# Sorted top-k lists folded one by one between the rounds, token ids in a table of their own, and slot sums on TensorE

### What does this kernel compute?

```python
x = x + tanh(g_xattn[0]) * cross_attention(layernorm(x), ctx_1024, ctx_1024, mask, Wq, Wk, Wv, Wo)
xf = layernorm(x).reshape(-1, 256)                 # 4096 tokens
vals, idx = top_k((xf @ Wr.T).T, 128)              # per expert, 48 of them
w = softmax(vals, axis=-1)
xg = xf[idx]
h = gelu(einsum('ecd,esdm->ecsm', xg, W1) + b1[:, None], approximate=False)
y = (einsum('ecsm,esmk->ecsk', h, W2) + b2[:, None]).reshape(48, 128, 256) * w[..., None]
x = x + tanh(g_ffn[0]) * zeros_like(xf).at[idx.reshape(-1)].add(y.reshape(-1, 256))
```

### What was edited?

The seven lists before the last are folded one after the other into a running best 128 (`fold`, 15 VectorE instructions for each of six lists), in the steps from k = 18 on, in the last steps and in the last round. In each round FIND_INDEX8 stands right after MATCH_REPLACE8 instead of a round later. GpSimd adds the list's base when it files places, so that `ids` holds token ids; they are stored in `idtab` list by list. The ids of the first six experts are gathered from `idtab`; `meta` for them is gathered later. The per-list slot terms are added up by matmuls into one PSUM bank in place of a VectorE reduction and an addition.

```diff
-META = 9
-AHEAD = 6
-LEAD = 3
+META = 7
+EARLY = 5
+JUMP = 6
...
+FIRST = 6
+FOLD = 1 + 2 * SORT
...
+            def store_ids(g):
+                sp.wait_ge(s["filed"], 2 * LT * (g + 1) + 4)
+                rows = idtab.rearrange("(e b u h c) w -> b h u e (c w)", e=E, b=B, u=2, h=GB)[g // GB][g % GB]
+                for half in range(2):
+                    sp.dma_start(rows[half], ids[G2 * half:G2 * half + E, g, :]).then_inc(s["ids_stored"], 16)
-            with sp.Fori(0, B) as b:
-                with sp.Fori(0, 4) as j:
+            for b in range(B):
+                for j in range(4):
                     store_normed(b, j, 0)
                     store_normed(b, j, 1)
+                    t = 8 * b + 2 * j
+                    if t % LT == 2 and t >= PICK + 1:
+                        store_ids((t - PICK - 1) // LT)
...
             for e in range(KEPT, KEPT + OVER_X):
                 load_w1(e)
                 load_w2(e)
+            for g in range((NT - PICK - 3) // LT + 1, NG):
+                store_ids(g)
...
-                pool.tensor_copy(lidx_by_step[:, q:q + 1, :], i8[:, v:v + 1].rearrange("p a r w -> p a (r w)")
-                                 ).then_inc(s["filed"], 1)
+                pool.tensor_scalar(ids_by_step[:, q:q + 1, :], i8[:, v:v + 1].rearrange("p a r w -> p a (r w)"),
+                                   listbase[:, q // LT:q // LT + 1], None, ALU.add).then_inc(s["filed"], 1)
...
-            pool.tensor_tensor(ids_f, lidx[:], listbase[:].rearrange("p (l a) -> p l a", a=1)
-                               .broadcast_to([LP, NG, CAP]), ALU.add).then_inc(s["ids_done"], 1)
-            pool.wait_ge(s["ids_done"], 1)
-            pool.tensor_copy(tab[:, :, :, 0].bitcast(U32), ids_f).then_inc(s["ids_done"], 1)
+            def table_ids(a, b):
+                pool.wait_ge(s["filed"], 2 * LT * b + 4)
+                pool.tensor_copy(tab[:, a:b, :, 0].bitcast(U32), ids[:, a:b, :]).then_inc(s["tab_ids"], 1)
+            pool.wait_ge(s["pt_ps"], len(GROUPS) * NT)
+            table_ids(0, NG - 1)
+            for q in range(STEPS - LT + 1, STEPS):
                 file(q, q % 2)
+            table_ids(NG - 1, NG)
+            def gather_ids(e):
+                pool.indirect_dma_start(first[:, e:e + 1], None, idtab,
+                                        bass.IndirectOffsetOnAxis(ap=slot_of[:, e:e + 1], axis=0)
+                                        ).then_inc(first_in[e], 16)
...
             def gather_tokens(e):
-                pool.wait_ge(meta_in[e % W], 16 * (e // W) + 16)
+                if e < FIRST:
+                    pool.wait_ge(first_in[e], 16)
+                else:
+                    pool.wait_ge(meta_in[e % W], 16 * (e // W) + 16)
...
             pool.wait_ge(s["slots_ready"], 1)
-            pool.wait_ge(s["table_stored"], 32)
+            pool.wait_ge(s["ids_stored"], 16 * 2 * NG)
             for u in range(2):
                 pool.wait_ge(x2_stored[u], 16 * NT // 2)
+            for e in range(3):
+                gather_ids(e)
+            for e in range(4):
+                gather_tokens(e)
+                if e + 3 < FIRST:
+                    gather_ids(e + 3)
+            pool.wait_ge(s["table_stored"], 32)
+            gather_meta(0)
+            gather_tokens(4)
+            gather_meta(1)
             pool.wait_ge(s["out_stored"], 16 * 2 * B)
-            for e in range(LEAD):
-                gather_meta(e)
-            for e in range(AHEAD):
-                gather_tokens(e)
-                if e + LEAD < META:
-                    gather_meta(e + LEAD)
             for e in range(E):
-                if e + AHEAD < E:
-                    gather_tokens(e + AHEAD)
+                for i in range(e + EARLY + (e > JUMP), min(e + EARLY + 1 + (e >= JUMP), E)):
+                    gather_tokens(i)
                 scatter(e)
-                if e + META < E:
-                    gather_meta(e + META)
+                if e == 0:
+                    gather_meta(FIRST)
+                for i in range(e + META + (e > FIRST - 2), min(e + META + 1 + (e >= FIRST - 2), E)):
+                    gather_meta(i)
+                if e + 2 < FIRST:
+                    gather_meta(e + 2)
...
+            def fold(n=1):
+                for i in range(folded[0], min(folded[0] + n, FOLD * (NG - 2))):
+                    l, stage, part = 1 + i // FOLD, (i % FOLD + 1) // 2, (i % FOLD + 1) % 2
+                    a, b = folds[(stage + 1) % 2], folds[stage % 2]
+                    if stage == 0:
+                        dve.wait_ge(s["filed"], 2 * LT * (l + 1) + 4)
+                    if i and (stage == 0 or part == 0):
+                        dve.wait_ge(s["premerge"], i)
+                    if stage == 0:
+                        ins = dve.tensor_tensor(b, a if l > 1 else lval[:, 0, :], lval[:, l, ::-1], ALU.max)
+                    else:
+                        ins = compare(dve, a, b, 1, CAP >> stage, part)
+                    ins.then_inc(s["premerge"], 1)
+                    folded[0] += 1
...
-                picking = k >= PICK
+                picking, folding = k >= PICK, k > PICK + 2 * LT
...
                     most_of(q, at, 0)
+                    if folding:
+                        fold()
                     take_out(q, at, 0)
+                    places_of(q, at, 0)
                     most_of(q, at, 1)
-                    places_of(q, at, -1)
+                    if folding:
+                        fold()
                     take_out(q, at, 1)
-                    places_of(q, at, 0)
+                    places_of(q, at, 1)
                     most_of(q, at, 2)
...
                 for rr in range(RS):
                     q = STEPS - LT + at
                     most_of(q, at, rr)
-                    places_of(q, at, rr - 1)
+                    fold()
                     take_out(q, at, rr)
-                    order_some()
-                    order_some()
-            assert next(ordering, None) is None
+                    places_of(q, at, rr)
+                    if at > 1:
+                        fold()
...
             for g in range(NG):
                 then(dve.tensor_scalar(above[:, g, :], slot_f, cuts[:, 0, g:g + 1], cuts[:, 1, g:g + 1], ALU.is_ge,
-                                       ALU.mult), g + 1 < NG)
-            then(dve.tensor_reduce(place, above.rearrange("p l c -> p c l"), AX.X, ALU.add))
-            then(dve.tensor_tensor(place, place, base_f, ALU.add))
+                                       ALU.mult), True)
...
             def weigh(e):
                 dve.wait_ge(s["back_ps"], e + 1)
+                if e < FIRST:
+                    dve.wait_ge(meta_in[e], 16)
...
-            pe.wait_ge(s["merge"], MERGE_PLACE)
-            pe.matmul(bank[0][:, 0:E], place, both[:], start=True, stop=True).then_inc(s["turn"], 1)
+            pe.wait_ge(s["consts"], C_MERGE)
+            pe.matmul(bank[0][:, 0:E], base_f, both[:], start=True, stop=False)
+            for g in range(NG):
+                pe.wait_ge(s["merge"], MERGE_CUTS + g + 1)
+                mm = pe.matmul(bank[0][:, 0:E], above[:, g, :], both[:], start=False, stop=(g + 1 == NG))
+            mm.then_inc(s["turn"], 1)
```

More of the change, by code:

```diff
@@ L72 @@
 PICK = GLAG + LT
-META = 9
-AHEAD = 6
-LEAD = 3
-ORDERING = list(enumerate((level, stage, part) for level in range(3) for stage in range(SORT + 1)
-                          for part in range(2 if stage or level == 1 else 1)))
+META = 7
[3 more added lines that the diff above has]
+FOLD = 1 + 2 * SORT
 V_CTX = 1 + KC
@@ L94 @@
 A_KEYS = A_GATE + HR
-MERGE_LIM, MERGE_SUM, MERGE_PLACE = 21, 39, 58
+MERGE_LIM, MERGE_SUM, MERGE_CUTS = 21, 39, 48
 def chunk(i):
@@ L137, in build @@
     table = nc.dram_tensor("table", [E * NL * CAP, 2], F32, kind="Internal").ap()
+    idtab = nc.dram_tensor("idtab", [E * NL * CAP, 1], U32, kind="Internal").ap()
     out_rows = out.rearrange("b n d -> (b n) d")
@@ L147, in build @@
             o_ready s_out p_sub oT_ps oT_sb y_ps x1_ready stat2 aggr2 var2 rstd2 x2_ready x2T_ps x2T_sb lg_ps lg_sb
-            loaded eight places taken filed out_stored premerge ids_done merge exp_done turn table_stored slots_ready
+            loaded eight places taken filed out_stored premerge tab_ids ids_stored merge exp_done turn table_stored slots_ready
             xg_ps xg_sb h_ps h_act y2_ps yT_sb back_ps yo_ready scattered""".split()
@@ L154, in build @@
         meta_in = [ctx.enter_context(nc.semaphore(f"meta_in{i}")) for i in range(W)]
+        first_in = [ctx.enter_context(nc.semaphore(f"first_in{i}")) for i in range(FIRST)]
         xg_in = [ctx.enter_context(nc.semaphore(f"xg_in{i}")) for i in range(XG)]
@@ L219, in build @@
         lval = sb("lval", [LP, NG, CAP])
-        lidx = sb("lidx", [LP, NG, CAP], BF16)
+        ids = sb("ids", [LP, NG, CAP], U32)
+        first = sb("first", [P, FIRST], U32)
         logit_by_group = logit[:].rearrange("p (h c) -> p h c", h=GB)
```

(99 more changed lines are left out.)

### What does the profiler show before the change?

How to read it: one execution, slowest core, us unless ns; L and a number is a source line. 1 busy time by engine, 2 the same in 40 slices (tenths; PEclk the granted TensorE clock), 3 DMA queues, 4 the chain that set the end, 5 groups by cost and what they waited for, 6 DMA issues and landing times. The chain is left out here.

```text
span 654.0 us, 13799 instructions
## 1 busy us (share of the span) xinstructions
PE 541.5 (83%) x4770; PEld 482.6 (74%) x4770; DVE 357.9 (55%) x1215; ACT 299.2 (46%) x745; POOL 346.7 (53%) x424
## 2 busy tenths in 40 slices
PE   4779899999999999985000699999999999989980
PEld 3578788888888888863000599999999999989870
DVE  2645449999999999999997022222222222222220
ACT  0156476777777777762002244444444444433430
POOL 3355555666665556641120756666556666655431
PEclk9869789999999999996555699999999999999995
DMA  8991000200020002002902188988989899878722
GB/s 234 359 363 60 10 17 18 91 17 18 18 82 18 18 19 81 18 18 87 324 1 49 55 238 240 253 239 245 254 231 251 239 255 241 241 216 232 206 24 24
DMA packets 79720, 91.55 MB, mean 140 GB/s; under 512 B 8453, under 2 KB 53158, under 8 KB 79654
## 3 DMA queue, kind: packets, MB, share of 16 engines
q1 hardware_dynamic: 67455, 76.88, 36.6%
q0 software_dynamic: 10752, 12.64, 11.6%
q10 hardware_dynamic: 1447, 1.18, 0.8%
HBM read 75.21 MB, written 15.47 MB: 139 GB/s over the span
## 5 line engine op out<-in xcount | busy, mean ns | idle before, releaser
L994 ACT ACTIVATE probT<-score_ps,b1T 128x128 f32<-128x128 f32 x384 | 109.8, 368 | 170.2 <-PE score_ps L1224 170.2
L1224 PE MATMUL score_ps<-xT,w 128*128 128x128 f32 x1024 | 133.2, 284 | 0.5 <-DVE xT L865 0.5
L1224 PEld LDWEIGHTS score_ps<-xT,w 128*128 128x128 f32 x1024 | 127.4, 199 | 1.5 <-DVE xT L865 0.9
L484 POOL DMA_INDIRECT out_dram<-x,meta x48 | 77.6, 1617 | 88.5 <-DVE x L882 64.6
L882 DVE TENSOR_SCALAR x<-bank,meta 128x256 f32<-128x256 f32 x48 | 23.2, 484 | 156.0 <-DMA out_dram<-x,meta 132.2
L419 POOL TENSOR_TENSOR prob<-top,prob 128x1232 f32<-128x1232 f32 x32 | 72.0, 2249 | 22.5 <-DVE top L638 22.5
L1118 PE MATMUL score_ps<-proj,probT 124*128 124x34 f32 (+2 forms) x640 | 77.7, 271 | 0.1
L1118 PEld LDWEIGHTS score_ps<-proj,probT 124*128 124x128 f32 (+1 forms) x640 | 77.2, 194 | 0.3 <-ACT probT L926 0.3
L466 POOL DMA_INDIRECT meta<-table,slot_of x48 | 47.3, 985 | 32.4 <-DMA table<-prob 18.1
L392 POOL TENSOR_SCALAR ln_var<-ln_mv 128x1 f32<-128x1 f32 (+1 forms) x40 | 9.3, 234 | 100.4 <-DVE ln_mv L669 69.6
L596 DVE MAX8 m<-work 112x8 f32<-112x256 f32 x128 | 53.6, 419 | 3.4
(11 more groups left out here) (180 smaller groups left out, 901.6 us busy)
## 6 DMA issues: line engine op xcount, KB each, us to landing
w<-in_L_ffn_W_dram SPq DMA_DIRECT2D x160, 256.0 KB, 3.8
xall<-in_L_ffn_W_dram SPq DMA_DIRECT2D x60, 256.0 KB, 3.9
proj<-in_L_ffn_W_dram SPq DMA_DIRECT2D x20, 256.0 KB, 3.8
xall<-in_x_dram SPq DMA_DIRECT2D x8, 512.0 KB, 10.3
normed<-x SPq DMA_DIRECT2D x32, 128.0 KB, 1.7
out_dram<-xall SPq DMA_DIRECT2D x8, 512.0 KB, 3.7
table<-prob ACTq DMA_DIRECT2D x2, 384.0 KB, 4.8
meta<-table,slot_of POOLq DMA_INDIRECT x48, 3.7
```

Source lines behind the costliest of these rows:

```text
L484: pool.indirect_dma_start(out_rows, bass.IndirectOffsetOnAxis(ap=meta[:, e, 0:1].bitcast(U32), axis=0), yo[:, e % 2, :], None, compute_op= ...
L994: act.activation(hT[:, e % 2, m, :], h_psum[e % 2][:, m, :], ACT.Gelu, bias=b1T[:].rearrange("p n c -> p (n c)")[:, NM * e + m:NM * e + m + 1]
L1224: mm = pe.matmul(h_psum[e % 2][:, m, :], w1[e % W][:, sl, k, c::2], xgT[:, e % 2, k, :], start=(k == 0), stop=(k == KC - 1))
```

### What were the times without the change?

| what | before |
| --- | --- |
| median of 3 runs, us | 656.21 |
| profiled execution: its own time, us | 655.85 |
| its span in the trace, us | 654.0 |
| PE busy | 541.5 us, 83% |
| DVE busy | 357.9 us, 55% |
| ACT busy | 299.2 us, 46% |
| POOL busy | 346.7 us, 53% |

### What was predicted before the run?

VectorE was taken to set the pace in picking steps: +13.5 us folds, -7 and -1 gaps, +5 list waits, -6 orderings, -2.3 hand-over, about +2 us in sum. Predicted 657 us, 80% range 649 to 666 us.

### What happened to the run time?

The edit cost 4.0% of the run time.

The kernel after took 682.72 us (median of 4 runs, 679.88 to 685.31), the kernel before 654.96 us in the same comparison: a ratio of 1.0404, 95% interval 1.0326 to 1.0483, so 4% slower. The profiled execution of after has a span of 678.1 us against 654.0 us, 24.1 us more.

The account below looks back on a forecast made before the run.

Parts of the forecast that it names:

- 64 of the 90 fold instructions fall into 16 such steps ... about 0.21 us each: +13.5 us: Picking steps of the top-k stage: folds added to VectorE's back-to-back work are paid in full, +13.5 us.
- The gaps in the picking steps: Top-k steps: folds and moved index searches fill VectorE's waits for just-issued instructions, some 0.45 us a step, -7 us.
- the steps without folds: Earlier picking steps of the top-k stage: gaps filled there too, -1 us.
- The waits for a list that GpSimd had yet to file: Top-k stage: for two of six lists the fold comes about 2.5 us before GpSimd files the list, +5 us.
- The 6 us for fewer and narrower orderings: Last steps and last round: 46 orderings, many wider, become 26 folds on VectorE's path, -6 us.
- The hand-over: From top-k to experts: first gather no longer waits for the table, starting near 356.5 instead of 358.76 us, -2.3 us.
- The opposite case: Slower, about 673 us, if each fold costs 0.24 us plus a 0.2 us wait and few gaps fill; slower: 0.09.

### Why was the prediction wrong?

The forecast was 657 us, no change, with a range of 649 to 666 us; the kernel took 682.72 us against 654.96 us.

**The main cause.** In 15 of the 16 steps from k = 18 on, the first of the four folds stands right behind the first MAX8, where GpSimd has just begun to subtract the row maxima, 2.25 us long. The fold, a maximum of two SBUF operands, then takes 2.16 us in place of 0.21 us. These 15 steps grew by 29.9 us; with the same folds moved to places later in the step, nothing else changed, 24.0 us of that went, and the kernel took 657.11 us, 0.5% over the kernel before. (The held folds are 28.2 us longer in sum; 4.2 us of that came back elsewhere in the steps when they were moved.) With one such maximum a step added to the kernel before at that early place it took 683.93 us, at a late place 651.36 us, one run each.

**The step that failed: "64 of the 90 fold instructions fall into 16 such steps ... about 0.21 us each: +13.5 us".** The price was read where GpSimd was idle, in the last round, and carried to a place where GpSimd works. For three folds a step it holds (0.20 to 0.21 us in the trace of after), for the first one it is low by a factor of ten: the 64 folds took 41.7 us and not 13.5. The step that was read for VectorE has GpSimd's subtraction in it, and nothing on VectorE paid for it there: MAX8, MATCH_REPLACE8 and FIND_INDEX8 ran through it at their usual 0.41 to 0.43 us. Timeline of before:

```profile
199.82 2.25 POOL L419 TENSOR_TENSOR prob<-top,prob 128x1232 f32<-128x1232 f32 x1 [0.45 <-DVE top L638]
...
200.29 0.41 DVE L606 MATCH_REPLACE8 work<-m,work 112x256 f32<-112x256 f32 x1
...
200.80 0.43 DVE L596 MAX8 m<-work 112x8 f32<-112x256 f32 x1
...
201.20 0.42 DVE L617 FIND_INDEX8 i<-m,work 112x8 uint32<-112x256 f32 x1
```

The operations of VectorE that the step had were no guide to one with two operands in SBUF.

The kernel before had shown the price elsewhere. Its sort of the last merge, 14 comparisons of 64 elements, took 5.08 us, under GpSimd's addition of the list bases and cast: the first took 1.80 us, to the end of the addition, and the third 0.99 us, to the end of the cast. After, with the bases added earlier, the same 14 took 2.73 us. Timeline of before:

```profile
337.48 2.05 POOL L458 TENSOR_TENSOR probT<-lidx,listbase 112x1024 f32<-112x1024 bf16 x1
...
337.81 5.08 DVE L132 TENSOR_TENSOR keyroom<-keyroom 112x64 f32<-112x64 f32 x14
339.59 1.11 POOL L461 CAST prob<-probT 112x1024 uint32<-112x1024 f32 x1
```

and of after:

```profile
365.78 0.30 POOL L472 COPY prob<-ids 112x128 uint32<-112x128 uint32 x1
365.81 0.41 DVE L823 TENSOR_TENSOR keyroom<-keyroom,lval 112x128 f32<-112x128 f32 x1 [0.69 <-issue]
366.25 2.73 DVE L132 TENSOR_TENSOR keyroom<-keyroom 112x64 f32<-112x64 f32 x14
```

These rows also are a gain that the prediction missed: -2.2 us for that sort.

The Trainium skill states the rule: "SBUF — State Buffer", section "Who interferes with whom", says that a VectorE instruction with two SBUF inputs contends with a GpSimd instruction that reads SBUF, for a port that is locked for one of them at a time. The traces agree: 2.16 us against a subtraction of 2.25 us, and 0.60 us once the subtraction came in four pieces of 0.70 us.

**The other terms.** The gaps in the picking steps are filled as forecast: the steps without folds fell from about 7.84 to about 7.67 us, 1.5 us up to k = 18 against 1 us forecast; and with the folds moved away from the subtraction a step of four folds is 8.2 us, where 7.82 + 4 x 0.21 - 0.45 = 8.2 us had been the sum. The waits for a list that GpSimd had yet to file were given as 5 us and were 2.7 us; with the subtraction cut into four pieces they were 5.0 us, so that the estimate holds once the hold is short, and the long hold had covered about half of these waits. The 6 us for fewer and narrower orderings in the last steps and the last round came to 0.1 us: -1.8 us in the last round, and +1.7 us from k = 33 on, where one list wait of 2.14 us fell and where VectorE now stands idle in the last steps (0.74 us for TensorE at one place); that taking instructions out of it therefore gave little back is not shown by a run. The hand-over gave 2.1 us against 2.3 us, in the two parts that were named. That the kernel came to 657.11 us, the very number forecast, once the folds were moved is partly luck: most of a forecast gain of 6 us did not come, while the forecast waits of 5 us for lists were not met in that order and a gain of 2.2 us had been missed.

**The opposite case** that the prediction gave, 673 us with a wait of 0.2 us at each fold, had the right side and not the cause: the waits are not at each fold, and they are no semaphore waits.

### What carries over to other kernels?

Before an instruction with two SBUF operands is put on VectorE, look at what GpSimd does at that moment, not only at whether VectorE has room: beside a GpSimd instruction of 2.25 us it cost 2.16 us here, half a step later 0.2 us. In a profile the sign is one form of instruction with two durations, whose long one ends with a GpSimd instruction; no idle time and no releaser is shown for it. Two ways out worked here, another place in the same step (657.11 us), and GpSimd's instruction cut into pieces (661.77 us, one run); they take the loss away, and neither makes the change a gain over the kernel before (654.67 us beside them).

### What was not expected of the hardware?

The hold goes by the kind of instruction: beside the same subtraction MAX8, MATCH_REPLACE8 and FIND_INDEX8 kept their 0.41 to 0.43 us. A VectorE TENSOR_TENSOR with one operand in PSUM, the memory of TensorE's results (`o_sb`, from `score_ps` and `den`), took 0.42 us beside another GpSimd instruction of 1.23 us as it did elsewhere. It starts beside the subtraction in none of the traces, and no run changes the place of an operand alone, so that two operands in SBUF are what counts is read from these kinds of instruction and not shown by itself.

GpSimd's subtraction was not slowed: it took 2.25 us with the fold waiting and without. Where VectorE comes first, GpSimd seems to wait in turn. In before, GpSimd's cast of places, 0.21 us in the median, took 0.57 us beside two maxima of VectorE and ended 0.08 us after them:

```profile
320.12 0.57 POOL L407 CAST lidx<-i 112x32 bf16<-112x32 uint32 x1
320.13 0.48 DVE L132 TENSOR_TENSOR keyroom<-keyroom 112x128 f32<-112x128 f32 x2
```

The recorded starts do not settle who comes first when they lie this close: here GpSimd's is earlier by 0.01 us and VectorE was not held, and a maximum at 337.49 us (L794), 0.01 us behind the start of GpSimd's addition of 2.05 us, took 0.29 us.

Between pieces of GpSimd's work VectorE got its turn: with four pieces of 0.70 us the first ran from 211.15 to 211.85 us, the record of the second starts at 211.81 us, and the fold ended at 211.92 us, 0.07 us after the first piece.

TensorE was granted less clock behind the slower VectorE: in the 15 steps the mean was 0.94 after, where TensorE was busy for 121.0 of 147.8 us, against 1.00 (2.4 GHz) before, where it was busy for 114.2 of 117.9 us. No cost of this is seen here: VectorE was busy for 145.3 of those 147.8 us.
